# Recurrent stage of a graph network: spreading products between the gates on TensorE, and two of four row tiles normalised on VectorE

## The diff under test

In the recurrent stage the row tiles 2 and 3 of a group are normalised on VectorE, between `shifts` and `new_input`; GpSimd keeps tiles 0 and 1. A semaphore `gru_hn_v` is added: TensorE waits on it before it turns the rows, and GpSimd before it overwrites the scale that VectorE reads. On TensorE, `spread` of the next group moves from behind the four gates to between gate h and gate i. Two semaphores elsewhere in the kernel are merged into one, `nought_set`, to make room.

```diff
@@ gru_nodes, gpsimd: power
+                if 0 <= c < Q:
+                    pool.wait_ge(S["gru_hn_v"], c + 1)
                 pool.tensor_tensor(rs[:, b, :, :], ve[:, b, :, :], half[:], ALU.pow).then_inc(S["gru_rs0"], 1)
@@ gru_nodes, gpsimd: normalise
-                for j in range(GROUP):
+                for j in range(GROUP // 2):
                     ins = pool.tensor_scalar(tile(hn[:, q % 2, :], j), tile(x[:, q % IN, :], j), rs[:, c % 2, 0, j:j + 1],
                                              nm[:, c % 2, 0, j:j + 1], ALU.mult, ALU.add)
                 ins.then_inc(S["gru_hn"], 1)
@@ gru_nodes, vector
+            def normalise(q):
+                c = q - 2
+                v.wait_ge(S["gru_nm0"], c + 3)
+                if q >= 2:
+                    v.wait_ge(S["gru_h_turned"], q - 1)
+                for j in range(GROUP // 2, GROUP):
+                    ins = v.tensor_scalar(tile(hn[:, q % 2, :], j), tile(x[:, q % IN, :], j), rs[:, c % 2, 0, j:j + 1],
+                                          nm[:, c % 2, 0, j:j + 1], ALU.mult, ALU.add)
+                ins.then_inc(S["gru_hn_v"], 1)
...
                 if q >= -1:
                     shifts(q - 1)
+                if 0 <= q + 1 < Q:
+                    normalise(q + 1)
                 if 0 <= q - 2 < Q:
                     new_input(q - 2)
@@ gru_nodes, tensor: turn_rows
                 pe.wait_ge(S["gru_hn"], q + 1)
+                pe.wait_ge(S["gru_hn_v"], q + 1)
@@ gru_nodes, tensor: loop
                 if 0 <= q - 2 < Q:
                     gate_r(q - 2)
                     gate_h(q - 2)
+                if 0 <= q - 1 < Q:
+                    spread(q - 1)
+                if 0 <= q - 2 < Q:
                     gate_i(q - 2)
                     gate_z(q - 2)
-                if 0 <= q - 1 < Q:
-                    spread(q - 1)
```

More of the change, by code:

```diff
@@ L164, in _ @@
         def _(pool):
-            pool.memset(nought[:], 0.0).then_inc(S["e0_nought"], 1)
+            pool.memset(nought[:], 0.0).then_inc(S["nought_set"], 1)
             pool.wait_ge(S["rows_known"], 1)
@@ L306, in _ @@
         def _(act):
-            act.wait_ge(S["e0_nought"], 1)
+            act.wait_ge(S["nought_set"], 1)
             for s in range(STEPS):
@@ L905, in _ @@
         def _(act):
-            act.wait_ge(S["nought_set"], K["side_passes"])
+            act.wait_ge(S["nought_set"], K["side_passes"] + 1)
             def clear(s):
@@ L1790 @@
 prefix e0_ready e0_bn e0_hist e0_hist_hot e0_mv e0_messages type_hot e0_sd e0_rs e0_nm
-e0_nought e0_signs has_known node_prefix places_known places_in_rows e0_turned e0_hT e0_msg
-gru_ve gru_half gru_mv_set gru_nm0 gru_h_turned gru_hn gru_n gru_d gru_z gru_e gru_turned_back gru_new gru_bn0
+e0_signs has_known node_prefix places_known places_in_rows e0_turned e0_hT e0_msg
+gru_ve gru_half gru_mv_set gru_hn_v gru_nm0 gru_h_turned gru_hn gru_n gru_d gru_z gru_e gru_turned_back gru_new gru_bn0
 gru_mv0 gru_rs0 gru_r gru_gate_h gru_t gru_gate_i gru_u gru_hT gru_gate_z gru_aT gru_gate_r
```

## The program it belongs to

```python
h = jnp.maximum(_layernorm(x, axis=-1), 0.0)
x = x + gnn0(h, ...)

# inside gnn0
messages = jax.ops.segment_sum(msg, dst, num_segments=num_nodes)
gi = messages @ W_ih.T + b_ih
gh = h @ W_hh.T + b_hh
r = sigmoid(i_r + h_r)
z = sigmoid(i_z + h_z)
n = tanh(i_n + r * h_n)
h_new = (1.0 - z) * n + z * h
# and for the next layer
h = jnp.maximum(_layernorm(x, axis=-1), 0.0)
```

## Baseline

| | |
|---|---|
| median of 3 runs | 3924.73 us (3917.3 to 3931.47) |
| profiled execution, its own time | 3919.03 us |
| span of its trace | 3917.1 us |
| recurrent stage, 98 groups | about 315 to 1125 us of the span |
| busy from 320 to 1080 us (760 us): PE | 711.65 us |
| POOL | 691.49 us |
| DVE | 516.46 us |
| ACT | 458.38 us |
| granted TensorE clock in that stretch | 1.00 of full speed |

### Profiler output for the unedited kernel

How to read it: one execution, slowest core, us unless ns; L and a number is a source line. 1 busy time by engine, 2 the same in 40 slices (tenths; PEclk the granted TensorE clock), 3 DMA queues, 4 the chain that set the end, 5 groups by cost and what they waited for, 6 DMA issues and landing times. The chain is left out here.

```text
span 3917.1 us, 68682 instructions
## 1 busy us (share of the span) xinstructions
PE 2925.6 (75%) x17690; PEld 2289.6 (58%) x17690; DVE 2347.1 (60%) x8720; ACT 1918.3 (49%) x4321; POOL 2635.3 (67%) x3102
## 2 busy tenths in 40 slices
PE   6887999999957779996444442666557778799888
PEld 4664555555537768885232331555457767677787
DVE  6775666666654458885111117866656656566666
ACT  9984666666645457775222320256653334423222
POOL 6767999999967742223777761467767756677676
PEclk9998999999979999997555555677879999999999
DMA  2213444444438776663111110067778867799888
GB/s 69 62 44 116 138 138 138 138 137 138 136 98 262 236 239 216 225 221 93 26 27 27 26 24 3 1 205 250 250 224 258 253 212 242 226 334 358 289 268 258
DMA packets 446213, 646.76 MB, mean 165 GB/s; under 512 B 81445, under 2 KB 172786, under 8 KB 445826
## 3 DMA queue, kind: packets, MB, share of 16 engines
q1 hardware_dynamic: 408194, 577.67, 45.0%
q0 software_dynamic: 37632, 64.70, 6.5%
HBM read 358.62 MB, written 257.80 MB: 157 GB/s over the span
## 5 line engine op out<-in xcount | busy, mean ns | idle before, releaser
L838 POOL DMA_INDIRECT e_rows<-h,src_row x392 | 400.7, 1022 | 119.3 <-issue 116.6
L1660 POOL TENSOR_SCALAR s_hot<-s_place,row_no 128x512 f32<-128x512 uint8 x196 | 314.0, 1605 | 177.1 <-DMA s_place<-place_d 165.8
L639 ACT ACTIVATE gru_h<-gru_x,gru_nm,gru_rs 128x128 f32<-128x128 f32 x392 | 161.6, 483 | 284.5 <-DVE gru_nm L589 284.5
L1092 POOL COPY gin_win<-sums 128x128 f32 x392 | 99.8, 297 | 292.0 <-PE gin_pW L1214 280.1
L1299 DVE BATCH_NORM_STATS2 gat_bn<-gat_rows_in 128x6 f32<-128x128 f32 x196 | 42.8, 281 | 414.1 <-DMA gat_rows_in<-x,src_row 414.1
L871 DVE TENSOR_TENSOR sums<-sums,e_pS 128x128 f32 x588 | 169.9, 289 | 196.9 <-PE e_pS L957 118.6
L916 ACT ACTIVATE e_side_T<-e_pT 128x512 f32<-128x512 f32 x196 | 106.7, 595 | 360.5 <-PE e_pT L965 360.5
L1367 PE MATMUL gat_pT<-ident,gat_h 128*128 128x128 f32 x196 | 54.6, 434 | 298.1 <-ACT gat_h L1334 298.1
L957 PE MATMUL e_pS<-e_hot,e_rows 128*128 128x128 f32 x1176 | 173.4, 293 | 132.6 <-DMA e_rows<-h,src_row 100.6
L1779 PE MATMUL s_pB<-s_zr,s_hot 128*128 128x128 f32 x1568 | 216.7, 281 | 74.2 <-issue 39.1
L1722 ACT ACTIVATE s_zr<-s_pW 128x512 f32<-128x512 f32 x196 | 117.0, 597 | 314.2 <-PE s_pW L1769 314.2
(11 more groups left out here) (325 smaller groups left out, 9323.7 us busy)
## 6 DMA issues: line engine op xcount, KB each, us to landing
e_side_rows<-h SPq DMA_DIRECT2D x196, 256.0 KB, 4.4
gru_x<-in_x SPq DMA_DIRECT2D x98, 256.0 KB, 2.7
gru_win<-sums SPq DMA_DIRECT2D x392, 64.0 KB, 1.9
x<-gru_x SPq DMA_DIRECT2D x98, 256.0 KB, 2.2
h<-gru_h SPq DMA_DIRECT2D x98, 256.0 KB, 2.0
q<-e_side_out SPq DMA_DIRECT2D x98, 256.0 KB
gin_x<-x SPq DMA_DIRECT2D x98, 256.0 KB, 4.4
gin_q<-q SPq DMA_DIRECT2D x98, 256.0 KB, 4.0
```

The lines of the kernel that those rows point to most:

```text
L639: ins = act.activation(tile(h1[:, o, :], j), tile(x[:, q % IN, :], j), ACT.Relu, bias=nm[:, c % 2, 1, j:j + 1], scale=rs[:, c % 2, 1, j:j ...
L838: pool.indirect_dma_start(g[:, k * GROUP + j, :], None, table, bass.IndirectOffsetOnAxis(K["src_row"][:, i:i + 1], 0), bounds_check=NODES_ ...
L1660: pool.tensor_scalar(pl[:, b, :], lr[:, k, :], K["row_no"][:, 0:1], None, ALU.is_equal).then_inc(hot_s, 1)
```

## Timing with the edit

Slower: a run takes 1.0% more time than it did.

| | before | after |
|---|---|---|
| median, runs of the same comparison | 3921.02 us | 3961.95 us |
| lowest to highest | 3913.05 to 3931.47 us | 3956.56 to 3967.48 us |
| ratio of after to before | | 1.0103, 95% interval 1.0073 to 1.0132 |
| profiled execution, its own time | 3919.03 us | 3956.56 us |
| span of its trace | 3917.1 us | 3954.4 us |

The kernel became slower by 1.0%, about 41 us by the medians. The recurrent stage itself took 866.6 us instead of 814.0 from the first `gru_nm` to the last, 52.6 us more. The other stages of the profiled execution were some 15 us shorter, and the change touches no work there; executions of one kernel spread over 11 to 18 us in this comparison. The stage is therefore the sharper measure of the two.

The account below looks back on a forecast made before the run. A loop through GpSimd, VectorE and ScalarE bounds each group at 8.15 us. Two tiles add 0.75 less 0.15, 0.6 us; over 98 groups some 59 us, rounded to 50: 3975 us, range 3940 to 4035.

Parts of the forecast that it names:

- the loop that sets the length of a group: Recurrent stage: GpSimd's power, VectorE's shift, ScalarE's normalising and tanh, GpSimd's mix, then the next power; 8.15 us a group.
- GpSimd's four tiles ran beside the loop: GpSimd's normalised tiles end before the tanh, 0.27 us wait each group; taking two off only lengthens that wait.
- the tiles on VectorE lie on the loop: VectorE normalises two tiles between the shift and the tanh's input, adding their time to the loop beyond the slack.
- two tiles cost 0.75 us: VectorE's two tiles before the tanh's input: 0.75 us in all, 0.45 at best, 1.3 if each waits for GpSimd's.
- The slack of 0.15 us: VectorE's input can be late by 0.19 us at most, perhaps 0.15 with the semaphore, before the tanh moves.
- the predicted 0.60: Net loss per group: 0.75 less 0.15 is 0.6 us, some 59 us over 98 groups.
- The step from 59 us down to 50: The summed loss over 98 groups, some 59 us, rounded down a little for overlap to 50.
- VectorE might have to wait for GpSimd's tiles: VectorE's tiles may wait while GpSimd normalises, as an 8-column operation taking 597 ns suggested; 1.3 us in all then.
- the move of TensorE's spreading products: TensorE's work stays the same and ScalarE copies the result only after tanh and gate z; given nothing.
- The strongest way to the other side: Tiles pass in under 0.2 us or GpSimd's mix runs faster: time near 3920 us; chance within 0.3% 0.08.

## Review

### Why the prediction was right

The forecast was 3975 us in a range from 3940 to 4035, slower by 50 to 59 us; measured were 3961.95 us and 41 us in that comparison, and 50 us when the split of the normalising was run alone against 19 runs of the kernel before. The direction, the mechanism and the size of the loss in the stage held.

The main cause: VectorE's two tiles stand between the shift and the input of the tanh, on the loop that sets the length of a group (power on GpSimd, shift on VectorE, tanh on ScalarE, mix on GpSimd, and the next power). They put that input 0.69 us later. Some 0.17 us of it were hidden, since the tanh had waited that long for ScalarE's own four tiles before; so the tanh came 0.51 us later, and a group, with a few hundredths more in the steps behind it, took 8.69 us instead of 8.15. Over 98 groups 0.54 us makes 53 us, and the recurrent stage grew by 52.6. With the same two tiles behind the tanh's input the kernel took 3909.93 us against 3908.26 before, no difference.

- That GpSimd's four tiles ran beside the loop, so that taking two away gains nothing, was read from its wait of 0.27 us for the tanh. Shown: with the tiles out of the loop GpSimd was busy 107 us less in 760 us, the time stayed as it was, and the wait grew to 1.40 us.
- That the tiles on VectorE lie on the loop: shown by moving them behind the tanh's input, and by the split without the other part of the change, 3958.45 us against 3908.26.
- That two tiles cost 0.75 us, 0.45 at best and 1.3 if each waits for one of GpSimd's: measured 0.69. It divides into 0.11 us for waiting on the shift's own result, where the next instruction had overlapped the shift before, 0.27 us for the first tile and 0.31 for the second (from the run with one tile on VectorE). That the middle value came so near is partly luck. Two overlapped tiles by the prediction's own figures, 0.36 and 0.25 us, make 0.61, and the 0.14 us on top have no row; the only reason it gives for more is a wait for GpSimd. The runs show some 0.06 us for that; the wait on the shift's result, which the prediction does not name, filled the place. The slack of 0.15 us was 0.17, which gives 0.52 us a group for the predicted 0.60; the trace has 0.54. The step from 59 us down to 50 had no row behind it.
- That VectorE might have to wait for GpSimd's tiles was a doubt about the size, and it did not come true. Two tiles took 0.66 us beside GpSimd's and 0.60 in a place where GpSimd was idle. With only one tile on VectorE, in front of the tanh's input, a group took 8.38 us; 8.15 us, with 0.10 for the wait and 0.29 for the tile and less the slack of 0.17, had given 8.37 before that run.
- That the move of TensorE's spreading products from behind gate z to between gates h and i is worth nothing: the move alone gave a ratio of 1.0010 with the interval 0.9995 to 1.0025. It holds gate z back by 0.9 us, and gate z had more to spare.
- The strongest way to the other side, that the two tiles pass in under 0.2 us or that GpSimd's mix gets faster, did not happen: its subtract took 1266 ns before and after.

The predicted 3975 us lie 13 us above the median. The part of it that belongs to the stage was right to a few microseconds. About 4 us come from the start of the sum, 3924.73 us, where the median of before in the comparison was 3921.02; the rest lies in the other stages, 15 us shorter in the profiled execution, as far as the spread of the runs lets one tell. No term of the sum stood for that. The page "Perfetto Trace Analysis" of the Trainium skill says under "Optimizing Scalar/DVE Operations" that moving work between GpSimd and VectorE might not help, since the two share an SBUF port. Here it did not help, but mainly for another reason: the tiles lay on the loop. Of the 0.66 us that they took, running beside GpSimd's tiles made some 0.06, an estimate from the run with the tiles behind the tanh's input.

### What to carry to other kernels

An engine that is busy 91% of a stretch (691.49 of 760 us) can still have slack in just the piece that is to be taken from it. The wait behind that piece, and what ends that wait, tell whether it has. Moving work to an engine that idles for 2.4 us a group helps or harms by the place in its program order: in front of a link of the loop the two tiles cost 50 us, behind it nothing. To price such a move, add the wait and the tiles up to the next link, take off the slack that another engine leaves there, and multiply by the number of turns.

### What the runs showed of the hardware

A short operation on VectorE can last until a longer one on GpSimd has ended. The 8-column `gru_var` operation takes 0.17 us where GpSimd's subtract is nearly done, and 0.65 where it starts in the middle of it. From 330 to 1085 us its mean was 642 ns before the change, 505 after it, and 172 with the tiles behind the tanh's input. Timelines of the kernel before, and then of the changed one, each with GpSimd's subtract beside it:

```profile
1040.07 1.27 POOL L527 TENSOR_TENSOR gru_new<-gru_hT,gru_gate 128x512 f32<-128x512 f32 x1 [0.26 <-ACT gru_gate L646]
...
1040.71 0.65 DVE L580 TENSOR_SCALAR gru_var<-gru_mv 128x8 f32<-128x8 f32 x1
```

```profile
1043.21 1.27 POOL L529 TENSOR_TENSOR gru_new<-gru_hT,gru_gate 128x512 f32<-128x512 f32 x1 [1.86 <-ACT gru_gate L660]
...
1044.00 0.50 DVE L582 TENSOR_SCALAR gru_var<-gru_mv 128x8 f32<-128x8 f32 x1
```

In both, VectorE's operation ends 0.02 us behind GpSimd's (1041.36 and 1041.34; 1044.50 and 1044.48), though it starts at different times. With the tiles behind the tanh's input it starts at 1048.83, 0.11 us ahead of the end of GpSimd's subtract, and lasts 0.17. The page "SBUF — State Buffer" of the Trainium skill says in the section "Who interferes with whom" that GpSimd and VectorE share a pair of ports, which some operations of VectorE, `tensor_scalar` among them, can take in their two-port modes, and that the one that issues later then waits until the earlier is done. These traces agree for this operation; that it is the ports was not tested. It lies off the loop here, so it costs nothing. The normalised tiles of the change are `TENSOR_SCALAR` instructions too, but started at nearly the same moment as GpSimd's they lost little: 374 ns a tile beside GpSimd's tiles, 342 ns a tile without them. Why the two differ stays open.

A normalised tile is about a quarter shorter on VectorE: a median of 342 ns where GpSimd is idle, against a median of 448 on GpSimd in the kernel before.
